# A selective scan with its C weighting moved to channel-major rows on GpSimd and its states summed in PSUM

### What is the reference?

```python
xm, res = jnp.split(x @ in_w.T + in_b, 2, axis=-1)            # 512 channels each
xm = silu(causal_conv4(xm) + conv_b)
x_dbl = xm @ xp_w.T                                           # 64 + 16 + 16 columns
delta = softplus(x_dbl[..., :64] @ dt_w.T + dt_b)
Bm, Cm = x_dbl[..., 64:80], x_dbl[..., 80:96]
A = -exp(A_log)                                               # 512 x 16 states
def step(h, ins):                                             # over 1024 tokens
    d_t, B_t, C_t, u_t = ins
    h = h * exp(d_t[:, :, None] * A) + (d_t * u_t)[:, :, None] * B_t[:, None, :]
    return h, einsum('bds,bs->bd', h, C_t)
y = (ys + xm * D_ssm) * silu(res)
return y @ out_w.T + out_b
```

### What does the change do?

The loop now has the half outside and the state inside, and runs chunk by chunk (128 chunks of 128x512 in a block) through rings: 4 banks of psD, 8 slots of decays, 8 slots of states. The last column of each state's first half is copied to `carry`. ScalarE does three of the four B scalings of a unit, GpSimd one. The columns of B and C come out of one product with those of the rank (96 rows), the C rows are stored to DRAM and loaded again, each broadcast to 128 partitions, into 4 slots; GpSimd multiplies each state chunk by its C row in place. TensorE turns the weighed states into psA with accumulation over the 16 states, in banks opened by a product of `xm` with a diagonal of D, and ScalarE copies each half out when its 16 states are in. The sums are no longer zeroed, and the D term after the loop is gone. The loops are unrolled, those over the batch rows too.

```diff
+            def broadcast_c(b, m):                 # on SyncE, ahead of and during each block's loop
+                blk = b * 2 + m
+                sp.wait_ge(act_drained, job_a(b, f"rank{m}", 1) + 1 + RING)
+                sp.dma_start(c_dram[blk * NS:(blk + 1) * NS, :], xd_sb[R + NS:R + 2 * NS, :]).then_inc(c_stored, 16)
+                sp.wait_ge(act_full, job_a(b, f"late{m}", 2 * KI - EARLY))
+                sp.wait_ge(c_stored, 16 * (blk + 1))
+                for v in range(2 * NS):
+                    half, n = divmod(v, NS)
+                    if v >= C_SLOTS:
+                        sp.wait_ge(c_weighed, blk * RUN + (v - C_SLOTS + 1) * KI)
+                    sp.dma_start(c_rows[:, v % C_SLOTS, :],
+                                 c_dram[blk * NS + n:blk * NS + n + 1, half * HALF:(half + 1) * HALF]
+                                 .broadcast_to([P, HALF])).then_inc(c_loaded[v % C_SLOTS], 16)
...
-                    with pool.Fori(0, NS - 1) as s:
-                        for half in range(2):
-                            scale_b(s + 1, half)
-                            add_last(s, half)
+                    def spread_b(v):
+                        half, n = divmod(v, NS)
+                        t = half * JT + JS
+                        if v >= 2:
+                            pool.wait_ge(dbu_full, blk * RUN + (v - 1) * KI)
+                        pool.tensor_scalar(g[:, v % 2, JS, :], uT[:, t, :], bc[:, t, n:n + 1],
+                                           1.0, ALU.mult, ALU.mult).then_inc(b_by_pool, 1)
+                    def weigh_c(r):
+                        half, n, f = chunk(r)
+                        if f == 0:
+                            v = half * NS + n
+                            pool.wait_ge(c_loaded[v % C_SLOTS], 16 * (blk * 2 * NS // C_SLOTS + v // C_SLOTS + 1))
+                            if half == 0:
+                                pool.wait_ge(scanned, blk * RUN + r + KI)
+                                first = r % H_SLOTS
+                                pool.tensor_copy(carry[:, n, :].unsqueeze(2),
+                                                 h_ring[:, first:first + KI, HALF - 1:HALF]).then_inc(carried, 1)
+                                pool.wait_ge(carried, blk * NS + n + 1)
+                        pool.wait_ge(scanned, blk * RUN + r + 1)
+                        pool.tensor_tensor(h_ring[:, r % H_SLOTS, :], h_ring[:, r % H_SLOTS, :],
+                                           c_rows[:, (half * NS + n) % C_SLOTS, :], ALU.mult).then_inc(c_weighed, 1)
+                    spread_b(0)
+                    spread_b(1)
+                    for r in range(RUN + WEIGH_AFTER):
+                        if r % KI == KI - 2 and r // KI + 1 >= 2 and r // KI + 1 < 2 * NS:
+                            spread_b(r // KI + 1)
+                        if r >= WEIGH_AFTER:
+                            weigh_c(r - WEIGH_AFTER)
...
-                def weigh_last(s, half):
-                    act.activation(weighed_h[:, half, :], psA[:, JS, :], ACT.Copy,
-                                   scale=bc[:, half * JT + JS, bass.ds(s + NS, 1)]).then_inc(c_weighed, 1)
+                def spread_b(v):                   # ScalarE, three tiles of four
+                    half, n = divmod(v, NS)
+                    if v >= 2:
+                        act.wait_ge(dbu_full, blk * RUN + (v - 1) * KI)
+                    for j in range(JS):
+                        t = half * JT + j
+                        act.activation(g[:, v % 2, j, :], uT[:, t, :], ACT.Copy, scale=bc[:, t, n:n + 1])\
+                           .then_inc(b_by_act, 1)
+                def decay(r):
+                    half, n, f = chunk(r)
+                    if r >= DA_SLOTS:
+                        act.wait_ge(scanned, blk * RUN + r - DA_SLOTS + 1)
+                    act.activation(da_ring[:, r % DA_SLOTS, :], dt[:, f, half * HALF:(half + 1) * HALF], ACT.Exp,
+                                   scale=negA[:, f, n:n + 1]).then_inc(da_ready, 1)
+                def keep_y(half):
+                    for j in range(JT):
+                        act.wait_ge(summed, blk * RUN + (half + 1) * CHUNKS)
+                        act.activation(yT[:, half * JT + j, :], psA[:, j, :], ACT.Copy).then_inc(y_kept, 1)
...
-                def inputs(s, half):
-                    for f in range(KI):
-                        pe.wait_ge(scanned, u * KI + (f + 2))
-                        for j in range(JT):
-                            mm = pe.transpose(psD[:, f, j * P:(j + 1) * P], g[:, half, j, f * P:(f + 1) * P], ident[:, :])
+                def fill(r):
+                    half, n, f = chunk(r)
+                    if f == 0:
+                        pe.wait_ge(b_by_act, JS * (blk * 2 * NS + r // KI + 1))
+                        pe.wait_ge(b_by_pool, blk * 2 * NS + r // KI + 1)
+                    if r >= RING:
+                        pe.wait_ge(scanned, blk * RUN + r - RING + 1)
                     for j in range(JT):
+                        mm = pe.transpose(psD[:, r % RING, j * P:(j + 1) * P],
+                                          g[:, (r // KI) % 2, j, f * P:(f + 1) * P], ident[:, :])
+                    mm.then_inc(dbu_full, 1)
+                def open_y(half):
+                    for j in range(JT):
+                        if half == 1:
+                            pe.wait_ge(y_kept, blk * TT + j + 1)
                         for f in range(KI):
+                            pe.matmul(psA[:, j, f * P:(f + 1) * P],
+                                      xm[:, f, (half * JT + j) * P:(half * JT + j + 1) * P], diag_d[:, f, :],
+                                      start=f == 0, stop=False, skip_group_check=True)
+                def add_y(r):
+                    half, n, f = chunk(r)
+                    if r % CHUNKS == 0:
+                        open_y(half)
+                    pe.wait_ge(c_weighed, blk * RUN + r + 1)
+                    for j in range(JT):
+                        mm = pe.matmul(psA[:, j, f * P:(f + 1) * P], h_ring[:, r % H_SLOTS, j * P:(j + 1) * P], ident[:, :],
+                                       is_transpose=True, start=False, stop=n == NS - 1, skip_group_check=True)
+                    mm.then_inc(summed, 1)
+                for r in range(FILL_AHEAD):        # FILL_AHEAD 2, SUM_AFTER 6, DECAY_AHEAD 4
+                    fill(r)
+                for r in range(RUN + SUM_AFTER):
+                    if r + FILL_AHEAD < RUN:
+                        fill(r + FILL_AHEAD)
+                    if r >= SUM_AFTER:
+                        add_y(r - SUM_AFTER)
...
-                dve.memset(yT_flat, 0.0).then_inc(y_zero, 1)
-                with dve.Fori(0, NS - 1) as s:
-                    scans(s, 1)
-                    sums(s, 0)
-                    scans(s + 1, 0)
-                    sums(s, 1)
+                for r in range(RUN):
+                    half, n, f = chunk(r)
+                    if f == 0 and half == 1:
+                        dve.wait_ge(carried, blk * NS + n + 1)
+                    if r >= H_SLOTS:
+                        dve.wait_ge(summed, blk * RUN + r - H_SLOTS + 1)
+                    dve.wait_ge(da_ready, blk * RUN + r + 1)
+                    dve.wait_ge(dbu_full, blk * RUN + r + 1)
+                    dve.tensor_tensor_scan(h_ring[:, r % H_SLOTS, :], da_ring[:, r % DA_SLOTS, :], psD[:, r % RING, :],
+                                           0.0 if half == 0 else carry[:, n, f:f + 1], ALU.mult, ALU.add)\
+                       .then_inc(scanned, 1)
...
-                        dve.scalar_tensor_tensor(y[:, f, cols], xm[:, f, cols], d_sb[:, f:f + 1],
-                                                 psD[:, bank_d(f"y{m}", j), :], op0=ALU.mult, op1=ALU.add)\
+                        dve.tensor_tensor(y[:, f, cols], psD[:, bank_d(f"y{m}", j), :], gate[:, f, cols], ALU.mult)\
                            .then_inc(dve_drained, 1)
```

More of the change, by code:

```diff
@@ L164, in decoder_layer @@
         bc = sb("bc", [P, TT, 2 * NS])
-        bcol = sb("bcol", [P, 2, JT])
+        carry = sb("carry", [P, NS, KI])
+        diag_d = sb("diag_d", [P, KI, P])
         mx = sb("mx", [P, 2, 8])
@@ L185, in decoder_layer @@
         rank_sb = g_flat[0:R, 0:T]
+        xd_sb = g_flat[0:R + 2 * NS, 0:T]
         xnT_flat = carve(KD * (T + 1))
@@ L197, in decoder_layer @@
         h_flat = carve(2 * KI * HALF)
-        h = h_flat.rearrange("p (u k t) -> p u k t", u=2, k=KI)
+        h_ring = h_flat.rearrange("p (r t) -> p r t", t=HALF)
         dtu = h_flat.rearrange("p (k t) -> p k t", k=KI)
         da_flat = carve(2 * KI * HALF)
-        da = da_flat.rearrange("p (u k t) -> p u k t", u=2, k=KI)
+        da_ring = da_flat.rearrange("p (r t) -> p r t", t=HALF)
+        c_rows = xnT_flat[:, 0:4 * HALF].rearrange("p (r t) -> p r t", t=HALF)
         squares_out = da_flat[:, 0:TT * D].rearrange("p (t d) -> p t d", d=D)
@@ L309, in decoder_layer @@
         dtu_ready = sem("dtu_ready")
```

(169 more changed lines are left out.)

36 lines of the change are left out of this document (4 added, 32 removed).

### What does the profiler show before the change?

The page is one execution under the profiler, slowest core; times in us unless marked ns, Lnnn a source line. Parts: engine busy times, 40 slices in busy tenths (PEclk is TensorE's granted clock), DMA queues, the critical chain, the costliest instruction groups (busy, mean ns, idle before and its releaser), DMA issues.

```text
span 3996.3 us, 55399 instructions
## 1 busy us (share of the span) xinstructions
PE 3044.1 (76%) x15210; PEld 2082.1 (52%) x15211; DVE 2771.9 (69%) x3623; ACT 1611.8 (40%) x2715; POOL 1364.3 (34%) x1595
## 2 busy tenths in 40 slices
PE   6778778967787787877777887777779629999950
PEld 3555555545555565555455545554555516666640
DVE  4996896469969954799699358977993303333339
ACT  5554553365455523654554245546542201211110
POOL 2551553025525510354355005534540150100034
PEclk9899899979988998899899988988999669999985
DMA  5000000000000000000000000000000221311112
GB/s 180 0 0 11 0 0 0 1 11 0 0 11 0 0 1 12 0 0 0 11 0 0 1 12 0 0 11 0 0 0 1 91 79 59 113 59 59 32 54 92
DMA packets 50596, 90.29 MB, mean 23 GB/s; under 512 B 9522, under 2 KB 35378, under 8 KB 50482
## 3 DMA queue, kind: packets, MB, share of 16 engines
q0 software_dynamic: 15392, 47.99, 3.5%
q1 hardware_dynamic: 31762, 39.15, 2.9%
q10 hardware_dynamic: 3328, 1.76, 0.2%
HBM read 51.25 MB, written 37.62 MB: 22 GB/s over the span
## 4 chain that ended last, share of the span: by engine, by line
PE 54%; DVE 23%; issue 13%; ACT 4%; POOL 2%; DVEq 1%; DMA 1%; POOLq 0%; ACTq 0%; SPq 0%
DVE arena L1347 15%; PE psA L1012 14%; PE psD L912 13%; PE psD L1220 6%; PE psA L912 6%; PE psD L998 5%; PE psD L1097 2%; PE psA L1072 2%; POOL xs_dram L619 1%; PE psA L959 1%; DVE arena L1333 1%; PE psD L1118 1%; PE psA L1211 1%; DVE arena L1331 1%; PE psA L906 1%
## 5 line engine op out<-in xcount | busy, mean ns | idle before, releaser
L1347 DVE TENSOR_TENSOR_SCAN arena<-arena,psD 128x512 f32<-128x512 f32 x1024 | 1201.8, 1258 | 37.0 <-PE psD L998 36.0
L998 PE MATMUL psD<-ident,arena 128*128 128x128 f32 x4096 | 674.1, 292 | 395.2 <-DVE arena L1347 337.0
L771 ACT ACTIVATE arena<-arena,negA 128x512 f32<-128x512 f32 x1024 | 656.0, 712 | 592.1 <-DVE arena L1347 592.0
L998 PEld LDWEIGHTS psD<-ident,arena 128*128 128x128 f32 x4096 | 449.0, 144 | 616.4 <-DVE arena L1347 569.0
L575 POOL TENSOR_SCALAR arena<-arena,bcol 128x512 f32<-128x512 f32 x1024 | 691.0, 694 | 143.4 <-DVE arena L1362 133.2
L1012 PE MATMUL psA<-ident,arena 128*128 128x128 f32 x4096 | 639.2, 295 | 34.8 <-DVE arena L1357 34.0
L1012 PEld LDWEIGHTS psA<-ident,arena 128*128 128x128 f32 x4096 | 473.5, 149 | 195.0 <-DVE arena L1357 194.7
L586 POOL TENSOR_TENSOR arena<-arena,zeros 128x512 f32<-128x512 f32 x256 | 279.2, 1091 | 753.1 <-ACT zeros L780 753.1
L1357 DVE SCALAR_TENSOR_TENSOR arena<-psA,bc,arena 128x512 f32<-128x512 f32 x768 | 531.6, 769 | 0.9
L912 PE MATMUL psD<-arena 128*128 128x512 f32 (+4 forms) x776 | 336.9, 570 | 43.5 <-POOL strip L533 28.7
L780 ACT ACTIVATE zeros<-psA,bc 128x512 f32<-128x512 f32 x256 | 175.9, 687 | 276.1 <-PE psA L1012 275.9
(11 more groups left out here) (201 smaller groups left out, 3616.9 us busy)
## 6 DMA issues: line engine op xcount, KB each, us to landing
arena<-in_W POOLq DMA_DIRECT2D x16, 1024.0 KB, 8.1
xs_dram<-zeros SPq DMA_DIRECT2D x20, 512.0 KB, 11.3
arena<-xs_dram SPq DMA_DIRECT2D x71, 128.0 KB, 2.0
ys_dram<-arena POOLq DMA_DIRECT2D x70, 128.0 KB, 2.0
arena<-in_x SPq DMA_DIRECT2D x4, 1024.0 KB, 5.6
arena<-in_b POOLq DMA_DIRECT2D x8, 512.0 KB, 8.5
out<-arena SPq DMA_DIRECT2D x4, 1024.0 KB, 4.7
x_dram<-arena SPq DMA_DIRECT2D x3, 1024.0 KB, 4.5
```

The lines of the kernel that those rows point to most:

```text
L771: act.activation(da[:, half, f, :], dt[:, f, half * HALF:(half + 1) * HALF], ACT.Exp, scale=negA[:, f, bass.ds(s, 1)]).then_inc(da_ready, 1)
L998: mm = pe.transpose(psD[:, f, j * P:(j + 1) * P], g[:, half, j, f * P:(f + 1) * P], ident[:, :])
L1347: dve.tensor_tensor_scan(h[:, half, f, :], da[:, half, f, :], psD[:, f, :], start, ALU.mult, ALU.add).then_inc(scanned, 1)
```

### How long did it take before?

| | |
|---|---|
| time, median of 3 | 4016.45 us (4011.32 to 4018.5) |
| profiled execution, span | 3996.3 us |
| TensorE (PE) busy | 3044.1 us, 76% |
| VectorE (DVE) busy | 2771.9 us, 69% |
| ScalarE (ACT) busy | 1611.8 us, 40% |
| GpSimd (POOL) busy | 1364.3 us, 34% |
| scans, L1347, 1024 of them | 1201.8 us |
| weighted sums, L1357, 768 | 531.6 us |
| turns into psD, L998, 4096 | 674.1 us |
| turns of the states, L1012, 4096 | 639.2 us |
| DMA | 90.29 MB, mean 23 GB/s |

### What happened to the run time?

Faster: a run takes 9.1% less time than it did.

The changed kernel took 3658.43 us (median of four runs, 3652.78 to 3660.78) against 4017.47 us for the kernel before on the same chip (4011.32 to 4030.67): a ratio of 0.9091, 95% interval 0.9069 to 0.9113. It is 359 us faster; 316 us were forecast, and the time lies inside the range.

What follows compares the result with a forecast made beforehand. VectorE was taken to bound the scan stage. Shorter units save 330 us, PSUM sums and pipeline fill add 90, dropped zeroing and D operations save 70: net 310 less, near 3,705; predicted 3,700, between 3,600 and 3,860 us.

Steps and rivals of the forecast that it cites:

- the stage: Scan stage: VectorE sets the time, 6.8 us a unit; 256 units make about 1,690 to 1,730 of the 4,016 us.
- the longest of its four engines: Scan loop after the change: GpSimd 5.1 us a unit, about 5.2 with carry copies; four engines between 4.6 and 5.2.
- the unit: Scan loop: four engines coupled by rings of 4 and 8 take 5.4 us a unit, 1,380 us for 256.
- TensorE's 5.05 us: Scan loop: TensorE still makes 32 turns a unit, 4 x 0.66 + 2.41 = 5.05 us, now with accumulation.
- the price of the sums in PSUM: Per block: D products and PSUM emptying about 8 us, one more pipeline fill 3 us; 90 us added over 8 blocks.
- the work that went away outside the loop: Per block: zeroing of the sums (3.5 us) and eight VectorE D operations (0.7 us each) go; 70 us saved.
- the forecast's 330 us: Scan stage: 256 units at 5.4 us take 1,380 us, 330 less than before.
- The way to the other side: GpSimd's products slow beside VectorE's scans: at 1.6 us each the kernel takes about 4,100 us; chance of slower 0.05.

### Why was the prediction right, and which of its terms were not?

**What set the time.** The prediction said that VectorE's four scans and three weighted sums per unit (one state, one half of the tokens) set the scan stage, and that the stage gets shorter because the sums leave VectorE. That holds, and it is the main cause of the 359 us: with the three sums alone left out of the old kernel, its order and its loops kept, it took 3572.39 us against 4011.47 (0.8896, interval 0.8865 to 0.8927), and VectorE was still busy 138.24 of 140 us, now with scans only. Unrolling the old kernel's loops, as the change does too, gave 4012.71 us, no difference. The old order without the sums already ran at the pace of the scans, 4.69 us a unit, so the new order is no gain of its own either; it serves to bring C to the states and the sum into PSUM.

**Where it took place.** Nearly all of it in the loops. In the profiled executions the eight loops, each from its first scan to its last sum or last turn, took 1,679 us before and 1,338 after, 342 less (a block 210.0 and 166.8, two of them 168.4), and what lies outside them up to the end of the last took 20 us less, 1,298 and 1,278. The code behind that point is the same; it took 1019.6 and 1043.8 us, but 1041.4 in the profiled execution of the kernel before with its loops unrolled, so this difference is not put down to the change.

**What sets the time now.** The prediction had GpSimd as the longest of its four engines, at 5.1 to 5.2 us a unit, and the trace bears that out: 5.13 us in the first half of the tokens, with the carry copy, and 4.88 in the second, with 2.6 us of waits in the 161 us from the first block's first product to its last. One more scaling on GpSimd stretched a unit by its full 0.68 us and the kernel from 3658.43 to 3796.84 us (one run); a quarter of the products cut to 4 columns brought 3519.13 us (one run). The changed kernel stands 86 us above the old one without its sums. Its loops are 120 us longer: 5.00 us a unit against 4.69 with scans alone is 79 us over 256 units, and the rest is mostly the start of each block; 26 us come back outside the loops, up to the end of the last.

**The first step that failed: the unit.** The forecast put 5.4 us on a unit, as four engines between 4.6 and 5.2 us, coupled by short rings, would hold each other up. It was 5.00, so 1,380 us for 256 units should have been 1,280, 100 us less. TensorE's 5.05 us were added up from groups of turns in the kernel before, 4 x 0.66 + 2.41 us. Each group counts the end of its last turn, and in the group of 2.41 us the weight loads twice wait for VectorE's sums, as the timeline of the kernel before has it:

```profile
562.04 0.42 PEld L1012 LDWEIGHTS psA<-ident,arena 128*128 128x128 f32 x4 [0.24 <-DVE arena L1357]
...
562.70 0.86 PEld L1012 LDWEIGHTS psA<-ident,arena 128*128 128x128 f32 x8 [0.24 <-DVE arena L1357]
```

Back to back, 8 turns take 0.87 us, so 32 take 3.5. VectorE's four scans take 4.47 and 4.69 us from start to start in the two halves, so it had 0.66 and 0.19 us to spare, and ScalarE waits about 0.7 us a unit in the first half. There was one slowest engine, and units at its own pace: the rings cost nothing once they were full.

**The second: the price of the sums in PSUM.** 90 us were put on filling the pipeline, opening the sums with the D products, and emptying PSUM at the change of half. The eight loops took 1,338 us where 256 units of 5.00 are 1,280, so it is 58 us, 7.2 a block. At the change of half TensorE made no state turn for 5.4 us and VectorE stood for 3.66 us, while GpSimd went on without a gap: the 8 slots of states absorbed it. The cost is at the start of a block. From the first scan to the carry copy ahead of the first product it takes 4.7 us (116.9 to 121.6 us), as that copy waits for four scans. Then the D products hold up the turns, these the scans, and these GpSimd, for 2.6 us, because the ring has nothing in it yet. In the third and seventh block the D products took 5.0 us instead of 3.74, at a granted clock of 0.71 and 0.74 where it was 1.00, and these are the two blocks of 168.4 us.

**The third: the work that went away outside the loop.** 70 us were credited for the zeroing of the sums and for the D operations, about 9 a block; what lies outside the loops got 20 us shorter in all. The multiply by the gate waits for ScalarE's Silu, and that stands behind the four copies out of PSUM and a table load. From the timeline of the changed kernel at the end of a block:

```profile
559.53 0.66 PE L1032 MATMUL psA<-ident,arena 128*128 128x128 f32 x4 [0.39 <-POOL arena L597]
...
560.23 2.07 ACT L792 ACTIVATE arena<-psA 128x512 f32<-128x512 f32 x4 [12.79 <-PE psA L1032]
562.31 1.28 ACT L828 ACT_TABLE_LOAD   x1
563.60 3.90 ACT L828 ACTIVATE arena<-arena 128x1024 f32<-128x1024 f32 x4
564.69 0.69 DVE L1373 TENSOR_TENSOR arena<-psD,arena 128x512 f32<-128x512 f32 x1 [8.65 <-ACT arena L828]
```

VectorE waits 8.65 us there, so its eight operations less buy little: from the last sum or turn to the end of the gate products it took 11.9 us before (328.8 to 340.7) and 10.4 after (283.8 to 294.3). At the head of a block the zeroing took 3.47 us, but the first scan also waits for an exponential behind a table load: from the end of the last delta*u to the first scan it was 8.8 us before (431.4 to 440.2) and is 6.8 after (386.6 to 393.4). Between these two places the first pair of blocks lost 1.6 us again (90.7 before, 92.3 after), and no run here shows by what.

**The sum again.** The loops before took 1,679 us, and not the 1,710 from which the forecast's 330 us are taken: 31 us less to win. From -310: -100 for the unit, -32 for the price, +50 for the work outside and +31 for the stage make -361, and in the profiled executions the last loop ended 361.5 us earlier; between the medians of the timed runs it is 359. That the forecast of 316 us came so near is in part luck: two terms made the time too long by 132 us together, and two made it too short by 81.

**The way to the other side.** The prediction feared that GpSimd's products get dearer when they stand back to back beside VectorE's scans, as a 128x1024 product at the softplus takes 2.77 us. It did not happen: 1092 ns in the mean of 1024 products, 1091 before. The Trainium skill, in "SBUF — State Buffer", section "SBUF: two separate sides", says that GpSimd and VectorE contend for a port pair only when VectorE runs in a two-port mode, or reads two inputs from SBUF while GpSimd reads SBUF. By that rule scans and products should not slow each other, and the trace agrees: the scan reads its decays from SBUF and its input from PSUM. The softplus product runs beside VectorE operations with two SBUF inputs, and at 2.76 us it is longer than the 2.25 us that half of a 128x2048 addition on GpSimd takes (4496 ns). There VectorE pays too: its operation that started at 96.06 us, inside a softplus product (95.43 to 98.19), took 3.22 us, and the same operation at 102.83 us, with GpSimd idle, 1.23.

### What carries over to other kernels?

When an engine without idle time is relieved, look for the one slowest engine that follows, by its start-to-start times, and not by the sum of its groups: a group's length includes the end of its last instruction, which the next group hides. Ask of every new stall whether the slowest engine stops in it; a ring of finished work in front of that engine makes a stall elsewhere free. And ask whether there is finished work in front of it yet: here the same stall was free in the middle of a block and cost 2.6 us at its start. Work taken off an engine that was waiting for a table load or another engine is worth what the wait allows, here 20 us of 70.

### What did the runs show of the hardware?

- A scan of 128x512 that starts from a column in SBUF takes 1255 ns in the mean, one that starts from the constant 0.0 takes 1200 ns. With a quarter of GpSimd's products cut to 4 columns, where the scans set the pace, that is 4.69 against about 4.5 us for four of them.
- 256 broadcast loads of 256 KB each, 67 MB in all, landed in 3.2 us at the median beside the loop. GpSimd waited 2.6 us in the first block's 161 us, and none of it for them; over the whole execution no wait of GpSimd ends with them.
- 32 D products of 128x128 took 3.74 us at a granted clock of 1.00 (125 to 129 us), and 5.0 us at 0.71 and 0.74 (811 to 816 and 2180 to 2185 us).
- The stretch behind the last loop, with the expert stage, took 1020 to 1044 us in the five profiled executions that store 70 expert results, and its code is the same in all. So differences of 20 us between single executions say nothing of the loops; the ends of the loops, 2976.7 and 2615.2 us, do. A kernel that leaves out part of the arithmetic can also change how much work a later stage gets: with 67 results it took 1006 us.
